# Values with high and low halves of the weights in one matmul for heads 0 to 10, and another order on ScalarE, VectorE and GpSimd

## The chip, the cores and the metric

One core of one Trainium2 chip runs the kernel. TensorE (matmuls and transposes), VectorE, ScalarE, GpSimd and SyncE (which only issues transfers here) each run a stream of instructions of their own, in order, and meet at semaphores. The metric is the device time of one execution in microseconds (us).

## The reference

A graph attention layer and a gated feed-forward layer, each added to its input. What the change touches is the attention: 384 nodes, 16 heads of width 64.

```python
q2 = (q @ wiq.T + biq).reshape(N, H, D).transpose(1, 0, 2)
k2 = (k @ wik.T + bik).reshape(N, H, D).transpose(1, 0, 2)
v2 = (v @ wiv.T + biv).reshape(N, H, D).transpose(1, 0, 2)
mask = _build_mask(edge_index, edge_type, edge_type_weights, x.dtype)
scores = jnp.einsum('hnd,hmd->hnm', q2, k2) * scale + mask[None]
attn = jax.nn.softmax(scores, axis=-1)
out = jnp.einsum('hnm,hmd->hnd', attn, v2)
out = out.transpose(1, 0, 2).reshape(N, OUT_F)
return out @ wo.T + bo
```

Before it stand a layer normalisation and the projections q, k and v; behind it the second normalisation and the feed-forward layer with quantised activations and weights.

## The kernel before

**Numbers in two parts.** Every large product is made in a format in which TensorE reads a reduced form of float32. To keep precision each operand x is held as a high part (x copied into the format) and a low part (x minus the high part), and a product is three matmuls into one accumulator: high by high, high by low, low by high. The helper `three` (lines 506 to 510) issues them, so the matmuls of nearly all products carry the lines 508, 509 and 510. ScalarE makes the high part (`high_part`, line 826, for weights; L949, L954, L884 for activations), and VectorE or GpSimd the low part (L1025, L414, L1242, L1248, L1161).

**Stages.** Seven products of eight weight units each run one after the other: V, V2, Q, Q2, K, K2, WO. A unit is 128x1024 weights, loaded by SyncE into a ring of four buffers `raw`, split into `w_hi` and `w_lo` in a ring of the same length. The units of K2 are still being computed while attention has begun, one half unit per slot. The products of V2 are kept as `v2_hi` and `v2_lo`, node rows by 1024 columns, two heads to every 128 columns (L918, L1194).

**Attention** runs in 16 slots, one per head, as a pipeline whose order is written out by hand in each engine's stream. In slot s:

- TensorE (loop at lines 696 to 707): half a unit of K2 (slots 0 to 10; twelve matmuls) or blocks of the output product (`first_rows`, slots 11 to 15); `turn_probs(s)`, nine transposes of the normalised probabilities of head s (L637); `scores(s + 2)`, six matmuls (L611, L612); `values(s - 1)`, three chunks of nodes by three matmuls (lines 641 to 652). `turn_probs(s)` waits for `pT_ready` of the slot before (its banks) and for `probs_ready`; `values(s - 1)` waits for `o_ready` of head s - 2 (its bank) and for `pT_ready`.
- ScalarE (lines 957 to 966): `k2_head` in even slots to 10 (two instructions, L884), `probs_head(s)` (pT_hi, L949), `exponentials(s + 2)` (three, L891, each waits for `scored`), `high_part` of a weight unit in slots 1, 3, 5, 7 and 8 to 11 (L826), `output_head(s - 1)` (o_hi, L954).
- VectorE (lines 1252 to 1261): `k2_tail` (two, L1161), `masked_max(s + 2)` (three, L1112: scores from PSUM plus mask, with the row maximum), `probs_tail(s)` (pT_lo, L1242), `inverse_sums(s + 2)` (three, L1121), `output_tail(s - 1)` (o_lo, L1248).
- GpSimd (lines 484 to 488): `normalise(s + 2)` (three, L476), then `low_part` of a weight unit (L414).
- SyncE copies k2_hi and k2_lo to the other half of the partitions (L317, L320) and loads the units of WO.

The names pT_hi and pT_lo are the two parts of the transposed probabilities; o_hi and o_lo those of the attention's output, which take over the tile `q2`, so that the trace names them q. In the trace the values' matmuls read "pT_hi,v_hi", "pT_lo,v_hi" and "pT_hi,v_lo". For an even head the output is 64 partitions wide, for an odd head 128, of which the upper 64 are used.

Of the kernel before, what the change touches and what calls it, by code (L numbers as in the profile page):

```python
# [5 lines left out]
P = 128  # L6
# [9 lines left out]
RING = 4  # L16
# [22 lines left out]
def gnn_ffn(nc, x, weights, bias_cols, bo, edge_cols, edge_rows, type_weights, clips, w_gate_up, w_down, layers, out):  # L39
# [14 lines left out]
    with ExitStack() as ctx:  # L54
        def sb(name, shape, dt, stack=ctx):
            return stack.enter_context(nc.sbuf_tensor(name, shape, dt))
# [82 lines left out]
        with ExitStack() as late:  # L139
            ffn_out = sb("ffn_out", [P, NT, F], F32, late)  # L140
            hqT = sb("hqT", [P, IT, N], BF16, late)
        v2_hi = sb("v2_hi", [P, NT, F], F32R)
        v2_lo = sb("v2_lo", [P, NT, F], F32R)

        with ExitStack() as attention:
            pT_hi = [sb(f"pT_hi{b}", [P, NT, N], F32R, attention) for b in range(2)]
# [123 lines left out]
        def turns_to(j):  # L270

            return sum(2 if kind == "gate_up" else 4 for kind, _ in FFN_JOBS[:j + 1])

        def unit(p, i):

# [2 lines left out]
        def k2_of_slot(s):  # L278

            return s // 2 + 2 if s % 2 == 0 and s // 2 + 2 < KT else None  # L280

        def split_in_slot(s):

            if s < 8:
                return unit(K2, 4) + s // 2 if s % 2 else None
            return unit(WO, s - 8) if s < 8 + RING else None
# [90 lines left out]
        def _(pool):  # L377
# [93 lines left out]
            pool.sem_inc(mask_ready, 1)  # L471

            def normalise(h):
                for m in range(NT):
                    pool.wait_ge(inv_ready, NT * h + m + 1)
                    pool.tensor_scalar(probs[h % 2][:, m, :], probs[h % 2][:, m, :], row_inv[:, h % 2, m:m + 1], 1.0,  # L476
                                       ALU.mult, ALU.mult).then_inc(probs_ready, 1)

# [3 lines left out]
            normalise(0)  # L482
            normalise(1)
            for s in range(HEADS):
                if s + 2 < HEADS:
                    normalise(s + 2)
                if split_in_slot(s) is not None:
                    low_part(split_in_slot(s))

            pool.wait_ge(scored, NT * HEADS)  # L490
# [14 lines left out]
        def _(pe):  # L505
# [134 lines left out]

            def values(h):

                first = h // 2 * 2 * D
                width = D * (1 + h % 2)
                if h:
                    pe.wait_ge(o_ready, h)
                pe.wait_ge(pT_ready, h + 1)
                for c in range(NT):
                    mm = three(bank[VALUES_BANK][0:width, 0:N], v2_hi[:, c, first:first + width],
                               v2_lo[:, c, first:first + width], pT_hi[h % 2][:, c, :], pT_lo[h % 2][:, c, :],  # L650
                               c == 0, c == NT - 1)
                mm.then_inc(values_done, 1)

            def output_block(h, m, k, u):
# [164 lines left out]
        def _(act):  # L819
# [89 lines left out]
            for i in range(KT):  # L909
                h = i // RING  # L910
                high_part(unit(V2, i) + AHEAD)
                if i % RING == RING - 1:
                    for m in range(NT):
                        if m < NT - 1:
                            act.wait_ge(v2_done, 2 * h + m + 1)
                        else:
                            act.wait_ge(unit_done, unit(V2, i) + 1)
                        act.activation(v2_hi[:, m, h * HALF:(h + 1) * HALF], bank[V2_BANKS[h][m]], ACT.Copy) \  # L918
                            .then_inc(v2_hi_ready, 1)
                if i == 3:  # L920
                    load_ffn(1)
# [33 lines left out]
                               bias=bias[a, BIAS[V2], h // 2:h // 2 + 1]).then_inc(o_hi_ready, 1)  # L955

            for s in range(HEADS):
                if k2_of_slot(s) is not None:
                    k2_head(k2_of_slot(s))
                probs_head(s)  # L960
                if s + 2 < HEADS:
                    exponentials(s + 2)
                if split_in_slot(s) is not None:
                    high_part(split_in_slot(s))
                if s:
                    output_head(s - 1)
            output_head(HEADS - 1)

# [40 lines left out]
        def _(dve):  # L1009
# [105 lines left out]

            def inverse_sums(h):

                b = h % 2
                for m in range(NT):
                    dve.wait_ge(exp_ready, NT * h + m + 1)  # L1120
                    dve.reciprocal(row_inv[:, b, m:m + 1], row_sum[:, b, m:m + 1]).then_inc(inv_ready, 1)  # L1121

            def pick(j):

# [47 lines left out]
            for i in range(KT):  # L1172
                h = i // RING
                low_part(unit(V2, i) + AHEAD)
                if i in (0, 2, 4):
                    if i == 0:
                        dve.wait_ge(norm_ready, NT - 1)
                        dve.wait_ge(bo_landed, 16)
                    dve.tensor_tensor(rows[:, i // 2, :], rows[:, i // 2, :], bo_all[:], ALU.add).then_inc(residual_ready, 1)
                if i == 0:  # L1180
                    dve.wait_ge(dead_ready, 1)
                    dve.tensor_scalar(alive[:], bank[4][:, 0:EC], -1.0, 1.0, ALU.mult, ALU.add).then_inc(alive_ready, 1)
                if i == 1:
                    dve.wait_ge(softplus_exp, 2)
                    step(dve.tensor_scalar(type_w[:, 4, :], type_w[:, 0, :], 0.0, None, ALU.max))
                    step(dve.tensor_tensor(type_w[:, 4, :], type_w[:, 4, :], type_w[:, 3, :], ALU.add))
                    step(dve.tensor_scalar(type_w[:, 4, :], type_w[:, 4, :], 1.0 / SCALE, None, ALU.mult))
                    step(dve.tensor_scalar(clip[:, 2, :], clip[:, 1, :], 1.0, None, ALU.add))
                    step(dve.reciprocal(clip[:, 3, :], clip[:, 2, :]))
                if i % RING == RING - 1:  # L1190
                    for m in range(NT):
                        s = slice(h * HALF, (h + 1) * HALF)
                        dve.wait_ge(v2_hi_ready, NT * h + m + 1)
                        dve.tensor_tensor(v2_lo[:, m, s], bank[V2_BANKS[h][m]], f32(v2_hi[:, m, s]), ALU.subtract) \  # L1194
                            .then_inc(v2_ready, 1)
                if i == 1:
                    round_ffn(0)
                if i == 5:
                    round_ffn(1)
# [43 lines left out]
                    .then_inc(pT_ready, 1)  # L1243

            def output_tail(h):
                a = HALVES[h % 2]
                dve.wait_ge(o_hi_ready, h + 1)
                dve.scalar_tensor_tensor(out=o_lo[a, h // 2, :], in0=bank[VALUES_BANK][a, 0:N],  # L1248
                                         scalar=bias[a, BIAS[V2], h // 2:h // 2 + 1], in1=f32(o_hi[a, h // 2, :]),
                                         op0=ALU.add, op1=ALU.subtract).then_inc(o_ready, 1)  # L1250

            for s in range(HEADS):
                if k2_of_slot(s) is not None:
                    k2_tail(k2_of_slot(s))
                if s + 2 < HEADS:
                    masked_max(s + 2)
                probs_tail(s)
                if s + 2 < HEADS:
                    inverse_sums(s + 2)
                if s:  # L1260
                    output_tail(s - 1)
            output_tail(HEADS - 1)

# [209 lines left out]
```

## Time and profile before

| | us |
|---|---|
| median of three executions | 338.30 (338.27 to 338.36) |
| the profiled execution | 338.34 |
| its span, first to last instruction | 336.6 |
| TensorE busy in the span | 322.8 |
| VectorE busy | 255.9 |
| ScalarE busy | 173.4 |
| GpSimd busy | 173.9 |

The profiled execution's own time is 0.04 us from the median, and its span leaves 1.7 us of it outside. Times in the rows below are microseconds from the start of the span. In a timeline a row has start, duration, engine, line, operation, what it writes and reads, how many instructions it merges and, in brackets, how long the engine had been idle before it and who ended that. A matmul's duration includes its way through the array; consecutive matmuls overlap, so the distance of their starts is what one costs. A window lists its bounds and length, then for PE, PEld (weight loads), DVE, ACT and POOL the busy time and the number of instructions, then the granted clock of TensorE as a share of full speed, and the transfers' share and rate.

### The profile page before, as it was taken

How to read it: one execution, taken by the hardware profiler on the slowest of the kernel's cores; microseconds unless marked ns; L12 is line 12 of the kernel's file. 1: busy time of each engine (PE TensorE's matmuls, PEld its weight loads, DVE VectorE, ACT ScalarE, POOL GpSimd, SP SyncE). 2: the span in 40 equal slices, each digit the busy share in tenths (PEclk: the TensorE clock that was granted, in tenths of full speed). 3: DMA queues.
4: the chain of work that ended last, by engine and by line, in shares of the span. 5: the costliest groups of instructions: out<-in, count | busy, mean ns of one | idle time of the engine just before them, and what ended most of it. 6: DMA issues, size and time to landing. Idle time of an engine off the chain costs nothing.

```text
span 336.6 us, 5282 instructions
## 1 busy us (share of the span) xinstructions
PE 322.8 (96%) x1901; PEld 297.2 (88%) x1901; DVE 255.9 (76%) x473; ACT 173.4 (52%) x285; POOL 173.9 (52%) x177
## 2 busy tenths in 40 slices
PE   4899999999999999999999999999999999999992
PEld 3799998888999999999999989999999878889760
DVE  4999999778477767857998477678668753768686
ACT  2934652333333355553335488778899853413620
POOL 5695686767677766600287346355567750110004
PEclk9999999999999999999999999999999999999997
DMA  7779545775828484698234640432254300000005
GB/s 270 282 262 342 214 125 183 180 261 125 302 75 216 184 249 135 190 279 298 69 123 137 184 129 2 109 111 65 47 148 135 126 0 2 1 0 2 2 0 187
DMA packets 28312, 48.37 MB, mean 144 GB/s; under 512 B 13712, under 2 KB 18688, under 8 KB 28288
## 3 DMA queue, kind: packets, MB, share of 16 engines
q1 hardware_dynamic: 23984, 40.92, 39.0%
q10 hardware_dynamic: 2096, 4.72, 4.2%
q0 software_dynamic: 2208, 2.42, 2.5%
q8 instruction: 15, 0.25, 0.3%
q14 instruction: 9, 0.07, 0.1%
HBM read 38.58 MB, written 3.96 MB: 126 GB/s over the span
## 4 chain that ended last, share of the span: by engine, by line
PE 84%; DVE 7%; ACT 5%; issue 1%; DMA 1%; DVEq 0%; ACTq 0%
PE psum L508 24%; PE psum L509 24%; PE psum L510 24%; PE psum L637 4%; PE psum L611 2%; PE psum L612 2%; ACT probs L891 2%; PE psum L772 1%; DVE pT_lo L1242 1%; PE psum L796 1%; DVE ffn_out L1411 1%; DMA rows<-x_rows 1%; DVE probs L1112 1%; DVE k_lo L1161 1%; ACT xT_hi L850 1%
## 5 line engine op out<-in xcount | busy, mean ns | idle before, releaser
L826 ACT ACTIVATE w_hi<-raw 128x1024 fp32r<-128x1024 f32 x56 | 58.6, 1054 | 17.6 <-PE psum L510 15.8
L450 POOL DMA_INDIRECT layer<-staged x48 | 54.9, 1144 | 24.5 <-issue 9.4
L414 POOL TENSOR_TENSOR w_lo<-raw,w_hi 128x1024 fp32r<-128x1024 f32 x20 | 50.4, 2525 | 29.8 <-ACT w_hi L826 27.7
L509 PE MATMUL psum<-xT_lo,w_hi 128*128 128x384 f32 x184 | 61.9, 336 | 0.0
L508 PE MATMUL psum<-xT_hi,w_hi 128*128 128x384 f32 x184 | 61.9, 336 | 0.0
L510 PE MATMUL psum<-xT_hi,w_lo 128*128 128x384 f32 x184 | 61.9, 336 | 0.0
L1025 DVE TENSOR_TENSOR w_lo<-raw,w_hi 128x1024 fp32r<-128x1024 f32 x36 | 45.8, 1275 | 7.0 <-ACT w_hi L826 6.8
L476 POOL TENSOR_SCALAR probs<-probs,row_inv 128x384 f32<-128x384 f32 x48 | 27.3, 587 | 38.1 <-DVE row_inv L1121 38.1
L878 ACT ACTIVATE yT_hi<-psum,bias 128x384 fp32r<-128x384 f32 x24 | 14.0, 583 | 56.9 <-PE psum L510 54.7
L508 PE MATMUL psum<-yT_hi,w_hi 128*128 128x384 f32 x128 | 43.1, 337 | 0.0
L510 PE MATMUL psum<-yT_hi,w_lo 128*128 128x384 f32 x128 | 43.1, 336 | 0.0
L509 PE MATMUL psum<-yT_lo,w_hi 128*128 128x384 f32 x128 | 43.0, 336 | 0.0
L509 PEld LDWEIGHTS psum<-xT_lo,w_hi 128*128 128x128 f32 x184 | 34.6, 188 | 0.0
L508 PEld LDWEIGHTS psum<-xT_hi,w_hi 128*128 128x128 f32 x184 | 34.6, 188 | 0.0
L510 PEld LDWEIGHTS psum<-xT_hi,w_lo 128*128 128x128 f32 x184 | 34.7, 188 | 0.0
L891 ACT ACTIVATE probs<-probs,neg_max 128x384 f32<-128x384 f32 x48 | 29.0, 606 | 2.6 <-DVE neg_max L1112 2.2
L1112 DVE CUSTOM_DVE_ANT_0 probs<-psum,mask 128x384 f32<-128x384 f32 x48 | 24.2, 553 | 6.8 <-PE psum L612 6.4
L466 POOL TENSOR_TENSOR mask<-mask,picked 128x1152 f32<-128x1152 f32 x4 | 14.4, 3600 | 24.6 <-DVE picked L1127 24.6
L508 PEld LDWEIGHTS psum<-yT_hi,w_hi 128*128 128x128 f32 x128 | 24.1, 188 | 0.4 <-DVE w_lo L1025 0.2
L510 PEld LDWEIGHTS psum<-yT_hi,w_lo 128*128 128x128 f32 x128 | 24.1, 188 | 0.0
L1242 DVE TENSOR_TENSOR pT_lo<-psum,pT_hi 128x1152 fp32r<-128x1152 f32 x16 | 21.6, 1353 | 3.2 <-ACT pT_hi L949 3.2
L509 PEld LDWEIGHTS psum<-yT_lo,w_hi 128*128 128x128 f32 x128 | 24.1, 188 | 0.0
(177 smaller groups left out, 687.7 us busy)
## 6 DMA issues: line engine op xcount, KB each, us to landing
raw<-weights SPq DMA_DIRECT2D x56, 512.0 KB, 4.3
ffn_raw<-w_gate_up ACTq DMA_DIRECT2D x6, 512.0 KB, 4.9
layer<-picked SPq DMA_DIRECT2D x3, 576.0 KB, 8.3
rows<-x_rows SPq DMA_DIRECT2D x3, 512.0 KB, 4.1
k_hi<-k_hi SPq DMA_DIRECT2D x16, 96.0 KB, 2.4
k_lo<-k_lo SPq DMA_DIRECT2D x16, 96.0 KB, 2.3
ffn_raw<-w_down ACTq DMA_DIRECT2D x4, 352.0 KB, 5.4
out_rows<-rows SPq DMA_DIRECT2D x5, 256.0 KB, 2.0
```

The lines of the kernel that those rows point to most:

```text
L414: pool.tensor_tensor(w_lo[:, r, :], raw[r][:], w_hi[:, r, :].bitcast(F32), ALU.subtract) \
L450: pool.indirect_dma_start(layers[g], bass.IndirectOffsetOnAxis(ap=staged[b][:, 0, g:g + 1], axis=0), staged[b][:, 1, g:g + 1], None).then_ ...
L466: pool.tensor_tensor(mask[:], mask[:], picked[j % 2][:], ALU.add).then_inc(picked_used, 1)
L476: pool.tensor_scalar(probs[h % 2][:, m, :], probs[h % 2][:, m, :], row_inv[:, h % 2, m:m + 1], 1.0, ALU.mult, ALU.mult).then_inc(probs_rea ...
L508: pe.matmul(out_ap, a_hi, b_hi, start=first, stop=False)
L509: pe.matmul(out_ap, a_hi, b_lo, start=False, stop=False)
L510: return pe.matmul(out_ap, a_lo, b_hi, start=False, stop=last)
L826: act.activation(w_hi[:, r, :], raw[r][:], ACT.Copy).then_inc(hi_split, 1)
L891: act.activation(probs[b][:, m, :], probs[b][:, m, :], ACT.Exp, bias=neg_max[:, b, m:m + 1], scale=-1.0, accum_out=row_sum[:, b, m:m + 1]) ...
L1025: dve.tensor_tensor(w_lo[:, r, :], raw[r][:], f32(w_hi[:, r, :]), ALU.subtract).then_inc(lo_split, 1)
L1112: dve.tensor_tensor_reduce(out=probs[b][:, m, :], in0=bank[m][:, 0:N], in1=mask[:, m, :], scale=-SCALE, scalar=3.0e38, op0=ALU.add, op1=AL ...
L1242: dve.tensor_tensor(pT_lo[h % 2][:], psum[:, 3:3 + NT, 0:N], f32(pT_hi[h % 2][:]), ALU.subtract) \
```

## The change

The values of a pair of heads are laid out in four quarters of 64 columns: high part of the even head, low part of the even head, low part of the odd head, high part of the odd head (`v2`, written with strided access patterns). For heads 0 to 10 (`SIDE_BY_SIDE`) `values` issues two matmuls per chunk in place of three: both parts of the weights stand side by side as 128 columns and are multiplied with pT_hi and with pT_lo. The product of the high part lands in the head's own 64 partitions, that of the low part in the other 64. VectorE's `output_tail` adds them: one more instruction with a wait on its own semaphore before it. The later heads keep three matmuls.

In slots 0 to 10 the orders become: ScalarE `high_part`, `k2_head`, `probs_head(s)`, `output_head(s - 1)`, `exponentials(s + 2)`; VectorE `k2_tail`, `probs_tail(s)`, `masked_max(s + 2)`, `output_tail(s - 1)`, `inverse_sums(s + 2)`; GpSimd `low_part` before `normalise`. `inverse_sums` is one reciprocal over three columns instead of three, in all slots, and waits for all three exponentials; `normalise` waits for it once. TensorE's order of blocks is unchanged.

```diff
-        v2_hi = sb("v2_hi", [P, NT, F], F32R)
-        v2_lo = sb("v2_lo", [P, NT, F], F32R)
+        v2 = sb("v2", [P, NT, KT, 4, D], F32R)
...
+        SIDE_BY_SIDE = range(11)
+        def by_head(ap):
+            return ap.rearrange("p (c e d) -> p c e d", e=2, d=D)
...
             def normalise(h):
+                pool.wait_ge(inv_ready, h + 1)
                 for m in range(NT):
-                    pool.wait_ge(inv_ready, NT * h + m + 1)
...
             for s in range(HEADS):
+                if s in SIDE_BY_SIDE and split_in_slot(s) is not None:
+                    low_part(split_in_slot(s))
                 if s + 2 < HEADS:
                     normalise(s + 2)
-                if split_in_slot(s) is not None:
+                if s not in SIDE_BY_SIDE and split_in_slot(s) is not None:
                     low_part(split_in_slot(s))
...
             def values(h):
-                first = h // 2 * 2 * D
-                width = D * (1 + h % 2)
+                e, pair = h % 2, h // 2
                 if h:
                     pe.wait_ge(o_ready, h)
                 pe.wait_ge(pT_ready, h + 1)
                 for c in range(NT):
-                    mm = three(bank[VALUES_BANK][0:width, 0:N], v2_hi[:, c, first:first + width],
-                               v2_lo[:, c, first:first + width], pT_hi[h % 2][:, c, :], pT_lo[h % 2][:, c, :],
-                               c == 0, c == NT - 1)
+                    quarters = v2[:, c, pair, :, :].rearrange("p q d -> p (q d)")
+                    if h in SIDE_BY_SIDE:
+                        both = quarters[:, 2 * e * D:2 * (e + 1) * D]
+                        pe.matmul(bank[VALUES_BANK][:, 0:N], both, pT_hi[e][:, c, :], start=c == 0, stop=False)
+                        mm = pe.matmul(bank[VALUES_BANK][:, 0:N], both, pT_lo[e][:, c, :], start=False, stop=c == NT - 1)
+                    else:
+                        high = quarters[:, 2 * D:4 * D] if e else quarters[:, 0:D]
+                        low = quarters[:, D:(2 + e) * D]
+                        mm = three(bank[VALUES_BANK][0:D * (1 + e), 0:N], high, low, pT_hi[e][:, c, :], pT_lo[e][:, c, :],
+                                   c == 0, c == NT - 1)
...
-                        act.activation(v2_hi[:, m, h * HALF:(h + 1) * HALF], bank[V2_BANKS[h][m]], ACT.Copy) \
+                        act.activation(v2[:, m, RING * h:RING * (h + 1), 0:4:3, :], by_head(bank[V2_BANKS[h][m]]), ACT.Copy) \
...
             for s in range(HEADS):
-                if k2_of_slot(s) is not None:
-                    k2_head(k2_of_slot(s))
-                probs_head(s)
-                if s + 2 < HEADS:
+                if s in SIDE_BY_SIDE:
+                    if split_in_slot(s) is not None:
+                        high_part(split_in_slot(s))
+                    if k2_of_slot(s) is not None:
+                        k2_head(k2_of_slot(s))
+                    probs_head(s)
+                    if s:
+                        output_head(s - 1)
                     exponentials(s + 2)
-                if split_in_slot(s) is not None:
-                    high_part(split_in_slot(s))
-                if s:
+                else:
+                    probs_head(s)
+                    if s + 2 < HEADS:
+                        exponentials(s + 2)
+                    if split_in_slot(s) is not None:
+                        high_part(split_in_slot(s))
                     output_head(s - 1)
...
             def inverse_sums(h):
-                b = h % 2
-                for m in range(NT):
-                    dve.wait_ge(exp_ready, NT * h + m + 1)
-                    dve.reciprocal(row_inv[:, b, m:m + 1], row_sum[:, b, m:m + 1]).then_inc(inv_ready, 1)
+                dve.wait_ge(exp_ready, NT * (h + 1))
+                dve.reciprocal(row_inv[:, h % 2, :], row_sum[:, h % 2, :]).then_inc(inv_ready, 1)
...
-                        dve.tensor_tensor(v2_lo[:, m, s], bank[V2_BANKS[h][m]], f32(v2_hi[:, m, s]), ALU.subtract) \
-                            .then_inc(v2_ready, 1)
+                        dve.tensor_tensor(v2[:, m, pairs, 1:3, :], by_head(bank[V2_BANKS[h][m]]),
+                                          f32(v2[:, m, pairs, 0:4:3, :]), ALU.subtract).then_inc(v2_ready, 1)
...
             def output_tail(h):
-                a = HALVES[h % 2]
+                a, other = HALVES[h % 2], HALVES[1 - h % 2]
+                rest = picked[1][a, h % 2, :]
                 dve.wait_ge(o_hi_ready, h + 1)
-                dve.scalar_tensor_tensor(out=o_lo[a, h // 2, :], in0=bank[VALUES_BANK][a, 0:N],
-                                         scalar=bias[a, BIAS[V2], h // 2:h // 2 + 1], in1=f32(o_hi[a, h // 2, :]),
-                                         op0=ALU.add, op1=ALU.subtract).then_inc(o_ready, 1)
+                ins = dve.scalar_tensor_tensor(out=rest if h in SIDE_BY_SIDE else o_lo[a, h // 2, :],
+                                               in0=bank[VALUES_BANK][a, 0:N], scalar=bias[a, BIAS[V2], h // 2:h // 2 + 1],
+                                               in1=f32(o_hi[a, h // 2, :]), op0=ALU.add, op1=ALU.subtract)
+                if h in SIDE_BY_SIDE:
+                    step(ins)
+                    ins = dve.tensor_tensor(o_lo[a, h // 2, :], bank[VALUES_BANK][other, 0:N], rest, ALU.add)
+                ins.then_inc(o_ready, 1)
             for s in range(HEADS):
                 if k2_of_slot(s) is not None:
                     k2_tail(k2_of_slot(s))
-                if s + 2 < HEADS:
+                if s in SIDE_BY_SIDE:
+                    probs_tail(s)
                     masked_max(s + 2)
-                probs_tail(s)
-                if s + 2 < HEADS:
+                    if s:
+                        output_tail(s - 1)
                     inverse_sums(s + 2)
-                if s:
+                else:
+                    if s + 2 < HEADS:
+                        masked_max(s + 2)
+                    probs_tail(s)
+                    if s + 2 < HEADS:
+                        inverse_sums(s + 2)
                     output_tail(s - 1)
             output_tail(HEADS - 1)
```

## Rows read from the trace of the kernel before

**Rows 1.** The page: span, and busy time of each engine.

```profile
span 336.6 us, 5282 instructions
PE 322.8 (96%) x1901; PEld 297.2 (88%) x1901; DVE 255.9 (76%) x473; ACT 173.4 (52%) x285; POOL 173.9 (52%) x177
```

**Rows 2.** Windows, slots 1 to 9: length, busy time by engine, clock.

```profile
201.39:252.41 51.02, 51.02 (x324) 49.01 (x325) 36.83 (x109) 42.21 (x86) 28.35 (x35) 1.00 0.29 79
```

**Rows 3.** Waits of slots 1 to 9: waiter, releaser, total, times, longest.

```profile
POOL probs L476 <- DVE row_inv L1121: 25.1, 10, 3.4
ACT pT_hi L949 <- PE psum L637: 7.2, 5, 1.6
```

**Rows 4.** Timeline of TensorE, one slot from its transposes to the next.

```profile
207.10 1.14 PE L637 MATMUL psum<-ident,probs 128*128 128x128 f32 x9
...
209.13 0.33 PE L508 MATMUL psum<-pT_hi,v_hi 128*128 128x384 f32 x1
...
210.69 0.34 PE L508 MATMUL psum<-yT_hi,w_hi 128*128 128x384 f32 x1
...
212.77 1.14 PE L637 MATMUL psum<-ident,probs 128*128 128x128 f32 x9
```

**Rows 5.** Groups by line and shape: busy us, mean ns; idle before.

```profile
L1194 DVE TENSOR_TENSOR v_lo<-psum,v_hi 128x512 fp32r<-128x512 f32 x6 | 4.2, 692 | 2.3 <-ACT v_hi L918 2.3
L1248 DVE SCALAR_TENSOR_TENSOR q<-psum,bias,q 64x384 fp32r<-64x384 f32 x16 | 9.8, 615 | 13.4 <-ACT q L954 13.4
```

**Rows 6.** Timeline: pT_hi of slot 0.

```profile
197.90 1.14 ACT L949 ACTIVATE pT_hi<-psum 128x1152 fp32r<-128x1152 f32 x1
```

**Rows 7.** Timeline of ScalarE and VectorE in slot 10.

```profile
252.61 1.18 ACT L884 ACTIVATE k_hi<-psum,bias 64x384 fp32r<-64x384 f32 x2 [0.19 <-PE psum L510]
...
253.81 1.14 ACT L949 ACTIVATE pT_hi<-psum 128x1152 fp32r<-128x1152 f32 x1
...
254.52 0.56 DVE L1112 CUSTOM_DVE_ANT_0 probs<-psum,mask 128x384 f32<-128x384 f32 x1
...
255.12 0.62 ACT L891 ACTIVATE probs<-probs,neg_max 128x384 f32<-128x384 f32 x1 [0.17 <-DVE neg_max L1112]
...
255.96 1.35 DVE L1242 TENSOR_TENSOR pT_lo<-psum,pT_hi 128x1152 fp32r<-128x1152 f32 x1
...
256.93 1.04 ACT L826 ACTIVATE w_hi<-raw 128x1024 fp32r<-128x1024 f32 x1
...
257.23 0.27 DVE L1121 RECIPROCAL row_inv<-row_sum 128x1 f32<-128x1 f32 x3
...
258.00 0.58 ACT L954 ACTIVATE q<-psum,bias 64x384 fp32r<-64x384 f32 x1
```

**Rows 8.** Timeline: pT_hi of slot 14 and the pT_lo that waits for it.

```profile
272.25 1.14 ACT L949 ACTIVATE pT_hi<-psum 128x1152 fp32r<-128x1152 f32 x1 [0.90 <-PE psum L637]
...
273.42 1.36 DVE L1242 TENSOR_TENSOR pT_lo<-psum,pT_hi 128x1152 fp32r<-128x1152 f32 x1 [1.42 <-ACT pT_hi L949]
```

**Rows 9.** Timeline: split of slot 11, o_hi of head 10, slot 12, next transposes.

```profile
261.68 1.04 ACT L826 ACTIVATE w_hi<-raw 128x1024 fp32r<-128x1024 f32 x1
...
262.62 0.56 ACT L954 ACTIVATE q<-psum,bias 64x384 fp32r<-64x384 f32 x1
...
263.22 0.61 DVE L1248 SCALAR_TENSOR_TENSOR q<-psum,bias,q 64x384 fp32r<-64x384 f32 x1 [0.97 <-ACT q L954]
...
263.76 0.54 DVE L1112 CUSTOM_DVE_ANT_0 probs<-psum,mask 128x384 f32<-128x384 f32 x1
...
265.19 1.34 DVE L1242 TENSOR_TENSOR pT_lo<-psum,pT_hi 128x1152 fp32r<-128x1152 f32 x1
...
266.58 1.20 PE L637 MATMUL psum<-ident,probs 128*128 128x128 f32 x9
```

**Rows 10.** Windows with gaps on TensorE, and the idle end.

```profile
310.00:312.00 2.00, 1.51 (x10) 0.67 (x7) 1.41 (x8) 1.99 (x3) 0.00 (x0) 1.00 0.00 0
...
333.00:336.60 3.60, 0.00 (x0) 0.00 (x0) 0.61 (x2) 0.00 (x0) 0.00 (x0) 0.50 0.71 255
```

More of the change, by code:

```diff
@@ L1191, in _ @@
                     for m in range(NT):
-                        s = slice(h * HALF, (h + 1) * HALF)
+                        pairs = slice(RING * h, RING * (h + 1))
                         dve.wait_ge(v2_hi_ready, NT * h + m + 1)
-                        dve.tensor_tensor(v2_lo[:, m, s], bank[V2_BANKS[h][m]], f32(v2_hi[:, m, s]), ALU.subtract) \
-                            .then_inc(v2_ready, 1)
+                        dve.tensor_tensor(v2[:, m, pairs, 1:3, :], by_head(bank[V2_BANKS[h][m]]),
+                                          f32(v2[:, m, pairs, 0:4:3, :]), ALU.subtract).then_inc(v2_ready, 1)
                 if i == 1:
```

## Prediction

> **What bounds the kernel now.** I read the page first: TensorE is busy for 322.8 of 336.6 us [rows 1]. An average says little about a stage, so I looked next at the windows. In slots 1 to 9 TensorE is busy for all of 51.02 us, while ScalarE has 42.21 and VectorE 36.83 [rows 2]. The waits of that stretch say the same: ScalarE waits 7.2 us for the transposes, in 5 slots [rows 3]. GpSimd idles 25.1 us for the reciprocals. So the stage is TensorE's today, but with only 17% of its time to spare on ScalarE, and the spare lies in the order of the work, which is what the change rewrites. The timeline gives the period: transposes start at 207.10 and again at 212.77, 5.67 us, and nine matmuls of `values` take 210.69 - 209.13 = 1.56, or 0.173 each [rows 4].
>
> **TensorE's part.** `values` of heads 0 to 10 loses 3 of 9 matmuls: 11 x 3 x 0.173 = 5.7 us, 0.52 per slot. A slot of TensorE then needs 5.67 - 0.52 = 5.15 us. This is a gain only if the other engines can go round in 5.15. The even heads' output becomes 128 wide instead of 64; an odd head is 128 wide already and costs the 0.173 above, so I take nothing for it.
>
> **The loop that the new order closes.** This is the part that decides. Before, VectorE made `masked_max(s+2)` while ScalarE was still copying pT_hi, so ScalarE could go from pT_hi straight on to the exponentials. Now VectorE takes pT_lo of slot s first, and `masked_max(s+2)` stands behind it. So in slot s: pT_hi (ScalarE), then pT_lo (VectorE), then the first masked maximum (VectorE), then three exponentials (ScalarE), then in ScalarE's own order the split and `k2_head` of slot s+1, then pT_hi of slot s+1. Each step needs the one before, by a semaphore or by the queue's order, so they add up whatever TensorE does:
>
> - from the start of pT_hi to the start of a waiting pT_lo: 273.42 - 272.25 = 1.17 [rows 8]
> - from pT_lo to the next VectorE instruction: 257.23 - 255.96 = 1.27 [rows 7]
> - from the first masked maximum to the exponential that waits for it: 255.12 - 254.52 = 0.60 [rows 7]
> - three exponentials: 256.93 - 255.12 = 1.81 [rows 7]. Together 4.85.
> - then a split, 262.62 - 261.68 = 0.94 [rows 9], or `k2_head`, 253.81 - 252.61 = 1.20 [rows 7], or both.
>
> `output_head` (0.58) costs nothing: it now lies between pT_hi and the exponentials, in the 1.87 us for which ScalarE waits for pT_lo and the maximum. With that cover gone it would cost its 0.58.
>
> Counted from pT_hi of slot 0 to that of slot 10, the ten steps end with: a split alone before slots 1, 3, 5, 7, 9 (5 x 5.79 = 28.95), `k2_head` alone before 2, 4, 6 (3 x 6.05 = 18.15), both before 8 and 10 (2 x 6.99 = 13.98). Sum 61.08. Before, the same way took 253.81 - 197.90 = 55.91 [rows 6, 7]. The difference is **+5.17 us**: where TensorE set 5.6 a slot, the loop sets 6.1, and TensorE's 5.15 disappears beneath it.
>
> **The way out of these slots.** From slot 11 the old order stands again. ScalarE goes from pT_hi of slot 10 by 4.85 to pT_hi of slot 11, then 1.16 for pT_hi (the maxima of head 13 come at 1.17 + 1.27 + 1.43 + 1.22 + 0.14 + 0.60 = 5.83, before these 6.01), exponentials 1.81, split 0.94, and reaches o_hi of head 10 after 8.76; before it was 262.62 - 253.81 = 8.81 [rows 7, 9], so -0.05. Behind o_hi VectorE makes `output_tail(10)`, three maxima and pT_lo of slot 12, for which the transposes wait (265.19 + 1.34 = 266.53, start 266.58 [rows 9]). VectorE idles 0.97 before that `output_tail`, so all behind it is on the path, and there the added instruction counts once: **+0.62**. Slots 12 to 15, the output product and the feed-forward layer keep their instructions and only move.
>
> **VectorE's addition.** The trace has no 64x384 sum of a PSUM and an SBUF tile. Its neighbours: the 128x512 subtraction takes 0.692 [rows 5] and the 128x1152 one 1.35 [rows 7], a slope of 1.03 ns per column, which gives 0.56 at 384; the 64x384 instruction with a scalar takes 0.615 [rows 5]; maxima of 384 columns follow one another at (265.19 - 263.76) / 3 = 0.48 [rows 9]. Bounds 0.45 and 0.70; I take 0.56 and 0.06 for the wait on the own semaphore, an estimate from 0.60 - 0.56, a completion seen from another engine. The Trainium skill, "VectorE: DVE Perf Modes", section "Two Vector instructions with no wait between them", lets a following instruction start before the former has finished unless it is held; the maxima show it (0.48 apart, 0.54 to 0.56 long). Behind a wait that overlap is lost, by that rule some 0.08 instead of my 0.06. In slots 1 to 10 the addition is hidden: VectorE's even slot is `k2_tail` 1.26, pT_lo 1.27, maxima 1.43, the pair 1.22, reciprocal 0.14 (an estimate: one third of 0.27 and room for a wait), 5.32 of 6.05. `values(s-1)` waits for `output_tail(s-2)`, which ends 1.17 + 1.27 + 1.43 + 1.22 = 5.09 after pT_hi of slot s-1; six matmuls later, near 6.3, o_hi may start, and ScalarE wants it at 5.79 + 1.16 = 6.95. So 0.6 us are spare there, and another 1.3 before the exponentials notice.
>
> **Edits with one answer.** v2 written in strides: 6 + 6 instructions (0.692 the low one) whose result the fourth unit of Q first needs; even doubled they add about 4 us behind some 12 us of Q's matmuls (three units of 24 x 0.173), nothing. GpSimd: the split first delays nothing, since `normalise(s+2)` waits for the reciprocal anyway (longest wait 3.4 [rows 3]); one reciprocal in place of three delays the first third of `normalise` by about 1.2, which ends near 7 us after pT_hi of slot s, while the transposes of slot s+2 come after 8.5. SyncE's loads follow the splits, which come earlier in their slots.
>
> **Sum.** 5.17 - 0.05 + 0.62 = +5.7 us on the profiled 338.34 (0.04 from the median): **344.1 us**.
>
> **Rivals.**
>
> *TensorE keeps the bound and the change does what it says.* Every slot drops to 5.15: 338.3 - 5.7 = 332.6. For it: TensorE is full today, and ScalarE's instructions alone (1.16 + 0.58 + 1.81 + 0.94 or 1.20) fill only 4.5 to 4.75. Against it: the order of the queues, which leaves ScalarE idle for 1.87 - 0.58 in every slot. The point from which it decides is a loop below 5.15, a full 0.95 less than the rows add up to. Chance 0.06.
>
> *The loop is shorter than I add it*, because overlaps of neighbours eat 0.5 per slot: no difference, 338.3. No row shows such an overlap in a chain of waits. Chance 0.04.
>
> *The VectorE pair joins the loop.* If it costs over 1.9 us more than 1.22, o_hi comes too late for the exponentials; each us beyond it costs 10 us in all. A pair of 3.6 would give 349. No row of this size takes over 0.7. Chance 0.02.
>
> *TensorE's clock falls.* TensorE will idle about 0.9 us a slot (6.1 - 5.15), and up to 2 us before slot 11, where both K2 and the first output blocks are done before pT_lo of slot 10. Today the granted clock is at 1.00 (2.4 GHz) throughout the slots, also in a window in which TensorE is busy 1.51 of 2.00 us; it is at 0.50 (1.2 GHz) only in the last 3.6 us, without any matmul [rows 10]. If one slot ran at the lower level, its 5.15 would be at most 10.3, 4.2 more than the loop hides: 348.3, two slots 352.5. The Trainium skill, "TensorE: Matmul & The Clock Gate", Part 1, says that idleness gates the clock to half, and that sustained work brings it back; by that rule alone the gaps of the new order could bring 348.3. The window above, at 1.00 with a quarter of it idle, speaks against it. Chance 0.04.
>
> **How the numbers follow.** The forecast has 0.84. Its own uncertainty: each handoff may be 0.06 off, ten slots, 0.6; the pair 0.1 to 0.2; half a slot more or less at the way out, where several waits lie within 0.3 of one another, 1.0. That gives 342.5 to 345.9; I widen it a little to 342.3 and 346.2, which leaves out the rivals. Faster by over 0.2% (what a measurement of this kernel can tell from no change): 0.06. Within 0.2%: 0.04. Slower: 0.90.
>
> **What would show it.** Right: pT_hi of slots 0 to 10 some 5.8 and 6.05 us apart in turn and 7.0 before slots 8 and 10; ScalarE idle over 1 us before the first exponential of a slot, released by the masked maximum; ScalarE no longer waiting for transposes; TensorE at about 86% in those slots, waiting for pT_lo, k2_lo or o_lo; 33 matmuls fewer. Wrong: a period near 5.15 with ScalarE waiting for L637, or `output_head` waiting for `values`, or a granted clock below 1.00 in the slots. It would also be wrong if the loop had a step that I read as serial and is not, above all the one from pT_lo to the maximum.

## The result, and the profile after

The changed kernel takes 344.51 us (344.30 to 344.71, five executions), the kernel before in the same session 338.27. The ratio is 1.0181, with a 95% interval from 1.0169 to 1.0193: **slower by 6.2 us**. The forecast was 344.1, with 342.3 to 346.2 around it.

The page of the changed kernel answers to [rows 1]:

```profile
span 342.8 us, 5194 instructions
PE 321.0 (94%) x1867; PEld 292.2 (85%) x1868; DVE 260.2 (76%) x452; ACT 172.7 (50%) x285; POOL 175.2 (51%) x177
L907 ACT ACTIVATE probs<-probs,neg_max 128x384 f32<-128x384 f32 x48 | 29.0, 606 | 17.7 <-DVE neg_max L1135 17.6
L1263 DVE TENSOR_TENSOR pT_lo<-psum,pT_hi 128x1152 fp32r<-128x1152 f32 x16 | 21.7, 1357 | 14.8 <-ACT pT_hi L965 14.8
```

No compute engine is much busier than before, yet all is longer. The last two lines, groups of instructions by line, say why: ScalarE idles 17.6 us ahead of exponentials until VectorE has the row maxima, and VectorE idles 14.8 us ahead of pT_lo until ScalarE has pT_hi. Two engines that wait for each other in turn are a loop. The waits of slots 1 to 9, which answer to [rows 3]:

```profile
POOL probs L484 <- DVE row_inv L1142: 29.1, 10, 4.6
ACT probs L907 <- DVE neg_max L1135: 12.4, 9, 1.4
DVE pT_lo L1263 <- ACT pT_hi L965: 10.5, 9, 1.8
...
PE psum L518 <- DVE k_lo L1182: 2.6, 4, 1.4
```

ScalarE's wait for the transposes, 7.2 us before, is gone from the list: TensorE is ahead of it now. One turn of the loop in the timeline, slot 4 (from 221.60) into slot 5, where [rows 7, 8] stood:

```profile
221.60 1.13 ACT L965 ACTIVATE pT_hi<-psum 128x1152 fp32r<-128x1152 f32 x1
...
222.77 1.36 DVE L1263 TENSOR_TENSOR pT_lo<-psum,pT_hi 128x1152 fp32r<-128x1152 f32 x1 [0.49 <-ACT pT_hi L965]
...
224.04 0.55 DVE L1135 CUSTOM_DVE_ANT_0 probs<-psum,mask 128x384 f32<-128x384 f32 x1
...
224.63 0.62 ACT L907 ACTIVATE probs<-probs,neg_max 128x384 f32<-128x384 f32 x1 [1.30 <-DVE neg_max L1135]
...
225.59 0.62 DVE L1270 SCALAR_TENSOR_TENSOR picked<-psum,bias,q 64x384 f32<-64x384 f32 x1
...
226.25 0.55 DVE L1275 TENSOR_TENSOR q<-psum,picked 64x384 fp32r<-64x384 f32 x1
226.44 1.04 ACT L842 ACTIVATE w_hi<-raw 128x1024 fp32r<-128x1024 f32 x1
226.83 0.18 DVE L1142 RECIPROCAL row_inv<-row_sum 128x3 f32<-128x3 f32 x1
227.51 1.14 ACT L965 ACTIVATE pT_hi<-psum 128x1152 fp32r<-128x1152 f32 x1
```

From pT_hi to pT_hi: 1.17 to pT_lo, 1.27 to the maximum, 0.59 to the exponential, 1.81 for the three, 1.07 for the split, 5.91 in all. Each of the two engines stands idle while the other does its part: ScalarE for 1.30 us before the exponentials, VectorE for 0.49 before pT_lo (1.68 in the next slot, which has no `k2_tail`).

The stage as a whole, by the starts of pT_hi in the timelines of ScalarE (slot 0, slot 10, slot 15):

| kernel | slot 0 | slot 10 | slot 15 | 0 to 10 | 10 to 15 |
|---|---|---|---|---|---|
| before | 197.90 | 253.81 | 276.07 | 55.91 | 22.26 |
| changed | 197.84 | 259.34 | 282.24 | 61.50 | 22.90 |

5.59 + 0.64 = 6.23, and the spans differ by 342.8 - 336.6 = 6.2. All of the loss lies here; nothing changed ahead of slot 0 or behind slot 15.

### The profile page after: what moved, and what is told of

It is laid out like the page before. It is cut to its first block, busy times and chain, and to the rows that moved or that the text cites. A ratio compares the mean times of both kernels' runs of the same rounds, so it can differ in the third digit from the quotient of the medians.

```text
span 342.8 us, 5194 instructions
## 1 busy us (share of the span) xinstructions
PE 321.0 (94%) x1867; PEld 292.2 (85%) x1868; DVE 260.2 (76%) x452; ACT 172.7 (50%) x285; POOL 175.2 (51%) x177
## 4 chain that ended last, share of the span: by engine, by line
PE 69%; ACT 16%; DVE 7%; issue 5%; DMA 1%; DVEq 0%
PE psum L518 20%; PE psum L520 20%; PE psum L519 20%; ACT probs L907 6%; ACT pT_hi L965 4%; ACT w_hi L842 2%; DVE probs L1135 2%; ACT k_hi L900 2%; PE psum L647 1%; PE psum L788 1%; PE psum L812 1%; DVE ffn_out L1443 1%; DMA rows<-x_rows 1%; DVE pT_lo L1263 1%; ACT xT_hi L866 1%
## 5 line engine op out<-in xcount | busy, mean ns | idle before, releaser
L458 POOL DMA_INDIRECT layer<-staged x48 | 56.0, 1167 | 23.3 <-issue 9.7
L842 ACT ACTIVATE w_hi<-raw 128x1024 fp32r<-128x1024 f32 x56 | 58.6, 1053 | 17.6 <-PE psum L520 15.8
L907 ACT ACTIVATE probs<-probs,neg_max 128x384 f32<-128x384 f32 x48 | 29.0, 606 | 17.7 <-DVE neg_max L1135 17.6
L1263 DVE TENSOR_TENSOR pT_lo<-psum,pT_hi 128x1152 fp32r<-128x1152 f32 x16 | 21.7, 1357 | 14.8 <-ACT pT_hi L965 14.8
```

The lines of the kernel that those rows point to most:

```text
L458: pool.indirect_dma_start(layers[g], bass.IndirectOffsetOnAxis(ap=staged[b][:, 0, g:g + 1], axis=0), staged[b][:, 1, g:g + 1], None).then_ ...
L842: act.activation(w_hi[:, r, :], raw[r][:], ACT.Copy).then_inc(hi_split, 1)
L907: act.activation(probs[b][:, m, :], probs[b][:, m, :], ACT.Exp, bias=neg_max[:, b, m:m + 1], scale=-1.0, accum_out=row_sum[:, b, m:m + 1]) ...
L1263: dve.tensor_tensor(pT_lo[h % 2][:], psum[:, 3:3 + NT, 0:N], f32(pT_hi[h % 2][:]), ALU.subtract) \
```

## The experiments

The theory is the loop: it exists because the maxima stand behind pT_lo. The rivals are the added sums on VectorE, which at some 0.6 us by eleven heads would also make 6 to 7 us, and ScalarE's order, with splits and k2 heads ahead of pT_hi.

**The maxima first.**

```diff
                 if s in SIDE_BY_SIDE:
-                    probs_tail(s)
                     masked_max(s + 2)
+                    probs_tail(s)
```

> The changed kernel with one swap: in slots 0 to 10 VectorE makes the masked maxima before pT_lo again, everything else as changed. Theory (loop pT_hi, pT_lo, maximum, exponentials, split or k2 head, pT_hi, because the maxima stand behind pT_lo): the loop is open, the slots go to TensorE's pace, pT_hi of slot 0 to that of slot 10 takes about 53.8 us instead of 61.5, the time is about 336.4 us, below the kernel before. Rival, the pair: eleven added sums at about 0.6 us each set the time (6.8 us less what is hidden), so the same work in another order stays near 344.5. Rival, the order on ScalarE: the split and the k2 head ahead of pT_hi delay the transposed probabilities, and the time stays at 343 or more, as ScalarE's order is unchanged.

Measured: 336.55 us, ratio to the kernel before 0.9949 (0.9932 to 0.9965). pT_hi runs from 197.98 to 251.60, 53.62 us. Two lines swapped take back 8 us and leave a kernel faster than before, with all eleven added sums and ScalarE's new order in place. Both rivals fall as causes of the loss by themselves. The window of slots 1 to 9 of this kernel shows TensorE full again but for half a us, and the waits from 208 to 250 us show what comes next, ScalarE's output head waiting for the values' matmuls:

```profile
202.69:251.60 48.91, 48.38 (x306) 47.18 (x305) 42.31 (x99) 42.95 (x88) 30.32 (x36) 1.00 0.30 87
```

```profile
POOL probs L484 <- DVE row_inv L1142: 18.6, 9, 4.1
ACT q L970 <- PE psum L662: 4.4, 7, 1.0
```

**Three matmuls and no added sum, in the new orders.**

```diff
-                    if h in SIDE_BY_SIDE:
+                    if False:
                         both = quarters[:, 2 * e * D:2 * (e + 1) * D]
...
-                ins = dve.scalar_tensor_tensor(out=rest if h in SIDE_BY_SIDE else o_lo[a, h // 2, :],
+                ins = dve.scalar_tensor_tensor(out=o_lo[a, h // 2, :],
...
-                if h in SIDE_BY_SIDE:
-                    step(ins)
-                    ins = dve.tensor_tensor(o_lo[a, h // 2, :], bank[VALUES_BANK][other, 0:N], rest, ALU.add)
```

> The changed kernel with the old values: three matmuls per chunk for all heads and one instruction in output_tail, but with all new orders and the new layout of v2. Theory (loop): neither TensorE's 33 matmuls nor the added sums are on the loop, so only the one exposed sum behind slot 10 goes: about 343.9 us, and 61.5 us from pT_hi of slot 0 to that of slot 10 as in the changed kernel. Rival, the pair: without the sums the time falls back to about 338.3. Rival, TensorE: with 5.67 us of matmuls per slot instead of 5.15 the time rises by up to 5.7 us to 350.

Measured: 343.81 us, ratio 1.0159 (1.0142 to 1.0176); pT_hi from 197.90 to 259.38, 61.48 us against 61.50. 33 matmuls more and 11 sums less move slots 0 to 10 by 0.02 us. Both are off the path there; the 0.70 us lie behind slot 10.

**Side by side values in the old orders.**

```diff
             for s in range(HEADS):
                 if k2_of_slot(s) is not None:
                     k2_tail(k2_of_slot(s))
...
+                if s + 2 < HEADS:
+                    masked_max(s + 2)
+                probs_tail(s)
+                if s + 2 < HEADS:
+                    inverse_sums(s + 2)
+                if s:
+                    output_tail(s - 1)
```

(and ScalarE's and GpSimd's loops as in the kernel before)

> The changed kernel's matmuls, layout, added sums and single reciprocal, but the old orders on ScalarE, VectorE and GpSimd in all slots. Theory (loop): no loop of pT_lo and the maxima, but the old order on ScalarE leaves little for the shorter slot: 55.1 us from pT_hi of slot 0 to slot 10 and about 1.5 us lost behind, 338.9 us in all, close to the kernel before. Rival, the pair: the eleven added sums are all here, so near 344.5. Rival, the change does what it says and the orders alone spoil it: 332.6.

Measured: 339.80 us, ratio 1.0041 (1.0027 to 1.0055); 0.9 above the expectation. pT_hi runs from 197.86 to 253.25, 55.39 us, and on to 277.59, 24.34 instead of 22.26. So the side by side values, with their sums and the single reciprocal, bring 0.5 us in slots 0 to 10 and lose 2.1 behind them. VectorE's timeline in a split slot shows why it brings so little:

```profile
225.05 0.56 DVE L1126 CUSTOM_DVE_ANT_0 probs<-psum,mask 128x384 f32<-128x384 f32 x1
...
226.49 1.35 DVE L1254 TENSOR_TENSOR pT_lo<-psum,pT_hi 128x1152 fp32r<-128x1152 f32 x1
227.81 0.18 DVE L1133 RECIPROCAL row_inv<-row_sum 128x3 f32<-128x3 f32 x1
229.23 0.61 DVE L1261 SCALAR_TENSOR_TENSOR picked<-psum,bias,q 64x384 f32<-64x384 f32 x1 [1.24 <-ACT q L968]
229.87 0.56 DVE L1266 TENSOR_TENSOR q<-psum,picked 64x384 fp32r<-64x384 f32 x1
230.46 1.27 DVE L1173 SCALAR_TENSOR_TENSOR k_lo<-psum,bias,k_hi 64x384 fp32r<-64x384 f32 x2
231.76 0.56 DVE L1126 CUSTOM_DVE_ANT_0 probs<-psum,mask 128x384 f32<-128x384 f32 x1
```

VectorE waits 1.24 us for the output head, which on ScalarE stands behind exponentials and split; then the pair and `k2_tail` stand ahead of the next maxima. That is another loop, over `output_tail`, and here the added sum is part of it. The run "the sum twice, in the old orders" tests this. Behind slot 10 the picture is the same: ScalarE waits 0.94, 0.71 and 0.57 us for the maxima in slots 10, 11 and 12, where the kernel before waits 0.17 in slot 10 and not at all in the next two.

**ScalarE's old order with VectorE's new one.**

```diff
                 if s in SIDE_BY_SIDE:
-                    if split_in_slot(s) is not None:
-                        high_part(split_in_slot(s))
                     if k2_of_slot(s) is not None:
                         k2_head(k2_of_slot(s))
                     probs_head(s)
+                    exponentials(s + 2)
+                    if split_in_slot(s) is not None:
+                        high_part(split_in_slot(s))
                     if s:
                         output_head(s - 1)
-                    exponentials(s + 2)
```

> The changed kernel with ScalarE's old order in slots 0 to 10 (k2 head, pT_hi, exponentials, split, output head), VectorE's new order kept. Theory (loop): the output head no longer lies in ScalarE's wait but behind the exponentials, so it joins the loop with 0.58 us a slot, and on top VectorE, which takes output_tail before it goes on to the next pT_lo, now waits for it: the way from pT_hi of slot 0 to slot 10 grows to about 67.4 us, the time to about 352.8. Rival, the order on ScalarE (splits ahead of pT_hi are the cost): the time falls to about 338 to 340. Rival, the pair: unchanged, 344.5.

Measured: 353.52 us, ratio 1.0455 (1.0433 to 1.0476); pT_hi from 198.07 to 265.46, 67.39 us. With the output head moved out of ScalarE's idle stretch the time is 9 us above the changed kernel's; the split is in the loop either way. Its place in the changed kernel was a cover, as the prediction had it, but the head's own 0.58 is not the whole of the rise: steps into odd slots, which here have no split behind the exponentials, take 5.95 us, not 4.85 + 0.58 = 5.43, mostly because VectorE waits for the output head before it goes on to `k2_tail` and pT_lo (pT_lo at 225.44, 1.56 after pT_hi at 223.88, instead of 1.17). And TensorE's granted clock, its share of full speed (2.4 GHz), fell in this run: it stands at 0.50 from 261 to 264 us, after TensorE had been idle for 2.16 us before 259.14, and again from 275 to 277, after 2.88 us idle before 273.63. The steps of pT_hi up to slot 10 are the same with it and without; the transposes of slot 12 took 1.75 us at that clock, and pT_hi waited 0.71 for them, which is about what the time lies above the expectation.

**The split inside the wait.**

```diff
                 if s in SIDE_BY_SIDE:
-                    if split_in_slot(s) is not None:
-                        high_part(split_in_slot(s))
...
                     if s:
                         output_head(s - 1)
+                    if split_in_slot(s) is not None:
+                        high_part(split_in_slot(s))
                     exponentials(s + 2)
```

> The changed kernel with the split of a weight unit moved on ScalarE in slots 0 to 10 from ahead of pT_hi to between the output head and the exponentials, where ScalarE waits for the masked maximum; VectorE's new order kept. Theory (loop): the split's 0.94 us leave the loop in slots 1, 3, 5, 7, 8, 9 and 10, seven times, since the wait of 1.3 us takes them in; 54.7 us from pT_hi of slot 0 to slot 10 and about 337.5 us. Rival, the orders act as a whole and VectorE's is the only one that counts: no change, 344.5. Rival, GpSimd: the later split delays its low part and the normalisation queued behind it, and the gain is eaten.

Measured: 338.00 us, ratio 0.9988 (0.9978 to 0.9997); pT_hi from 198.09 to 253.07, 54.98 us. Steps into odd slots fall from 5.91 to 4.96 (224.94 after 219.98), those into even slots, with no split, stay near 6.05. So between the exponentials and pT_hi the split is paid in full, and ahead of the exponentials it is nearly free (0.95 of its 1.07 us are gained). The changed kernel's slower time thus needs both the order on VectorE, which closes the loop, and what ScalarE has in it: without the split the loop still sets the pace (4.96 and 6.06 in turn), but a pace like the kernel before's.

**Maxima first, and exponentials before the output head.** The first experiment's swap and this:

```diff
                     probs_head(s)
+                    exponentials(s + 2)
                     if s:
                         output_head(s - 1)
-                    exponentials(s + 2)
```

> The changed kernel with two swaps in slots 0 to 10: VectorE makes the maxima before pT_lo, and ScalarE the exponentials before the output head. Theory: with the loop open and ScalarE no longer waiting for the values, the slots reach TensorE's 5.15 us in slots 2 to 7; 51.8 us from pT_hi of slot 0 to slot 10, about 334.5 us. Rival, VectorE is the next bound (5.3 us of work in an even slot): no better than the one swap, 336.5.

Measured: 334.57 us, ratio 0.9893 (0.9877 to 0.9910); pT_hi from 197.77 to 249.21, 51.44 us.

```profile
202.49:249.21 46.72, 46.72 (x301) 46.43 (x300) 42.25 (x99) 43.14 (x89) 29.20 (x34) 1.00 0.33 91
```

Nine slots in 46.72 us are 5.19 each, TensorE without a gap: the 5.15 that the rival "the change does what it says" had named. VectorE is at 42.25 of 46.72 and is not the bound. The rival's 332.6 us are not reached: slots 0 to 10 take 4.5 us less than before, not 5.7, and the way from slot 10 to slot 15 is 22.88 us instead of 22.26.

**The sum twice.**

```diff
                     ins = dve.tensor_tensor(o_lo[a, h // 2, :], bank[VALUES_BANK][other, 0:N], rest, ALU.add)
+                    step(ins)
+                    ins = dve.tensor_tensor(o_lo[a, h // 2, :], bank[VALUES_BANK][other, 0:N], rest, ALU.add)
```

> The changed kernel with the added sum of output_tail made twice for each of the eleven heads, with a wait between: 0.62 us more VectorE work per slot. Theory (loop): hidden in slots 1 to 10, on the path once, behind slot 10: about +0.6 us, 345.1. Rival, the pair is in the loop: up to 11 x 0.6 = 6.8 us more, 351.

Measured: 345.63 us, 1.1 above the changed kernel in an earlier session (ratios 1.0216 and 1.0181 to the kernel before). pT_hi runs from 197.81 to 259.28, 61.47 us: hidden there, as expected. Behind slot 10 it counts nearly twice. The exponentials of head 13 begin at 265.33 without a wait in the changed kernel; here they wait:

```profile
265.75 0.62 ACT L907 ACTIVATE probs<-probs,neg_max 128x384 f32<-128x384 f32 x1 [0.38 <-DVE neg_max L1135]
...
271.54 0.62 ACT L907 ACTIVATE probs<-probs,neg_max 128x384 f32<-128x384 f32 x1 [1.17 <-DVE neg_max L1135]
```

The prediction had the maxima of head 13 only 0.18 before ScalarE needs them (5.83 against 6.01). The second sum is made for head 9 as well, ahead of those maxima: it uses the margin up, and pT_hi of slot 12 comes 0.59 us later after slot 10 than in the changed kernel. Made for head 10, it costs another 0.51 by pT_hi of slot 13; the second wait above, 1.17, is 0.66 in the changed kernel.

**The sum twice, in the old orders.** The same two lines, added to the version with the old orders.

> The version with side by side values in the old orders (339.8 us), with the added sum made twice and a wait between. In the changed kernel the second sum cost 1.1 us. Theory: in the old orders VectorE's output_tail stands behind the exponentials and ahead of the next maxima, so the sum is in a loop of its own there (maxima, pT_lo, transposes, pT_hi, exponentials, split, output head, output_tail, k2 tail, maxima: two slots) and costs 0.6 us in every slot or second slot: between 3 and 6 us more, about 345.3. Rival: the added sum is hidden in slots 1 to 10 whatever the order, as in the changed kernel: about 341.

Measured: 345.66 us, ratio 1.0215 (1.0198 to 1.0232), 5.9 above the 339.80 of the version it doubles. (The two were run in different sessions, the kernel before at 338.23 and 338.38.) pT_hi runs from 198.00 to 257.30, 59.30 us against 55.39. The same instruction that costs nothing in ten slots of the changed kernel costs 3.9 us in these ten, and 1.8 more on the way to slot 15: in the old orders it lies in the loop over `output_tail`. The first exponential of slot 4, in the old orders with the sum made once:

```profile
221.22 0.62 ACT L905 ACTIVATE probs<-probs,neg_max 128x384 f32<-128x384 f32 x1 [0.94 <-DVE neg_max L1126]
```

and made twice:

```profile
222.87 0.62 ACT L905 ACTIVATE probs<-probs,neg_max 128x384 f32<-128x384 f32 x1 [1.53 <-DVE neg_max L1126]
```

The cost is not 0.6 in every slot: the steps go from 5.57 to 6.15 and 5.90 in turn. The price of the sum is set by the order around it.

**The swap alone in the kernel before.**

```diff
-                if s + 2 < HEADS:
-                    masked_max(s + 2)
-                probs_tail(s)
+                if s < 11:
+                    probs_tail(s)
+                    masked_max(s + 2)
+                else:
+                    if s + 2 < HEADS:
+                        masked_max(s + 2)
+                    probs_tail(s)
```

> The kernel before with one part of the change alone: in slots 0 to 10 VectorE makes pT_lo ahead of the masked maxima. Three matmuls, three reciprocals, ScalarE's and GpSimd's old orders. Theory (loop): pT_hi, pT_lo, maximum, three exponentials (4.85 us), then in ScalarE's old order the output head 0.58 and, into an even slot, split and k2 head: 5.4 us into an odd slot, 7.6 into an even one; 65.5 us from pT_hi of slot 0 to that of slot 10 instead of 55.9, the time about 349.3. Rival, the pair or the side by side values cost the time: no change, 338.3.

Measured: 349.98 us, ratio 1.0340 (1.0323 to 1.0357); pT_hi from 197.81 to 263.08, 65.27 us. ScalarE in slot 4:

```profile
223.09 1.14 ACT L949 ACTIVATE pT_hi<-psum 128x1152 fp32r<-128x1152 f32 x1
226.12 0.62 ACT L891 ACTIVATE probs<-probs,neg_max 128x384 f32<-128x384 f32 x1 [1.90 <-DVE neg_max L1112]
...
228.06 0.58 ACT L954 ACTIVATE q<-psum,bias 64x384 fp32r<-64x384 f32 x1
228.66 1.13 ACT L949 ACTIVATE pT_hi<-psum 128x1152 fp32r<-128x1152 f32 x1
...
275.38 1.14 ACT L949 ACTIVATE pT_hi<-psum 128x1152 fp32r<-128x1152 f32 x1 [1.20 <-PE psum L637]
```

Without any other part of the change, the order pT_lo before maxima alone makes the loop, 5.57 us here, and 7.44 into the next even slot (236.10 after 228.66), where 5.4 and 7.6 were expected. This is the cause, shown by adding it and by taking it away. The last row, pT_hi of slot 12, shows a second effect. TensorE had been idle for 2.34 us before 270.29, and its granted clock stands at 0.50 from 272 to 275 us. The transposes of slot 12 take 2.06 us there instead of 1.1 to 1.2, and pT_hi waits 1.20 for them. This lies behind slot 10 and is no part of the 65.27; it is of the size of the 0.7 us by which the time lies above the expectation.

**All sixteen heads side by side.** The version of the two swaps, and:

```diff
-                    if h in SIDE_BY_SIDE:
+                    if h < HEADS:
...
                 else:
+                    if split_in_slot(s) is not None:
+                        high_part(split_in_slot(s))
                     probs_head(s)
                     if s + 2 < HEADS:
                         exponentials(s + 2)
-                    if split_in_slot(s) is not None:
-                        high_part(split_in_slot(s))
                     output_head(s - 1)
```

> The version of the two swaps, with the side by side values for all 16 heads and, in slot 11, the split ahead of pT_hi. In slots 11 to 15 ScalarE keeps exponentials before the output head. Theory: slots 13 and 14 are TensorE's (three matmuls fewer each), the last heads' matmuls come off one by one; 5 x 0.52 = 2.6 us less work, of which some 1.8 come through: about 332.9 us. Rival: behind slot 10 the chain over output_tail and pT_lo sets the pace, every added sum costs there 0.6 us and the time is that of the two swaps or above, 334.5 to 336.

Measured: 332.93 us, ratio 0.9840 (0.9824 to 0.9857). This beats both kernels, by 5.4 us the one before. pT_hi runs from 197.94 over 249.37 to 271.30: 51.43 and 21.93 us.

## Why the prediction was right, and which terms were off

**The loop.** Its place, its members and its cause are as predicted. The sum of ten steps was 61.08 and the trace has 61.50. The term that was too small is the split: 0.94, read where an output head follows it [rows 9]. Followed by pT_hi it takes 1.07 (227.51 - 226.44), so the steps into slots 3, 5, 7 and 9 are 5.91 and not 5.79; only the one into slot 1, where the split took 0.95, is 5.81. [Rows 7] held the longer value too, 258.00 - 256.93 = 1.07. Against that, steps into slots 2, 4 and 6 came out 0.01 to 0.04 under 6.05.

**The way out.** Predicted 11.38 - 0.05 + 0.62 = 11.95 from pT_hi of slot 10 to pT_lo of slot 12, measured 271.34 - 259.34 = 12.00. Two misses cancel in it by luck: from pT_hi of slot 10 to that of slot 11 it is 4.96 and not 4.85, and from there to the exponentials 1.03 and not 1.16. The pair lasts 225.59 to 226.83, 1.24 with the way to the reciprocal, against 1.22; for an even head it is 1.12 (219.44 to 220.56). Its first instruction occupies VectorE for 226.25 - 225.59 = 0.66 (0.64 for an even head): the full 0.62 and more, with no overlap, while the maxima without a wait start 0.48 apart. The Trainium skill ("VectorE: DVE Perf Modes", "Two Vector instructions with no wait between them") says that a held instruction starts only when every earlier one has finished, and holds one whose input starts in another group of 32 partitions than what was read last from that memory; the trace agrees. The sum reads the other half of the values' bank and also stands behind a wait, so the trace does not tell which of the two took the overlap. The reciprocal, which reads from partition 0, starts 0.58 after the sum of an odd head, whose input from SBUF starts at partition 64, and 0.48 after that of an even one. The statement that the sum counts once held for this sum (0.70 by the run without it), but not for the next: with 0.18 us to spare at one more place, a second one counted 1.1. (The range's three terms are at most 1.8 us together, which gives 342.3 at the lower end; the 342.5 given there is a slip.)

**The rivals.** TensorE's 5.15 were real, but lay under the loop; in the two-swap version they come out as 5.19. (What spoke for this rival, ScalarE's instructions at 4.5 to 4.75 us a slot, leaves out slots 8 and 10, where split and `k2_head` stand together and make 5.69.) The clock did not fall in this kernel: the window from pT_hi of slot 1 to that of slot 10 reads

```profile
203.65:259.34 55.69, 50.74 (x300) 45.24 (x298) 41.82 (x99) 42.85 (x90) 30.77 (x37) 1.00 0.27 76
```

with the longest gap on TensorE at 1.4 us. The Trainium skill ("TensorE: Matmul & The Clock Gate", Part 1) has idleness gate the clock to half. This trace does not show it; two of the experiments do, with TensorE idle for 2.2 to 2.9 us just before. So this rival was a real one: behind the gaps of this kernel the clock stayed at 1.00, behind three longer ones it fell. It did not behind every long one: in the version with ScalarE's old order TensorE was idle for 2.16 us before 210.54 as well, and the clock stayed at 1.00. TensorE is busy 50.74 of 55.69, 91%, where I had said 86%: a busy row includes the way through the array, so short gaps between starts do not show as idle.

**Hidden parts.** The wider outputs, the strides in v2, GpSimd's order and the single reciprocal had been costed at nothing. For the wider outputs the trace shows it: the matmuls of an even head, 128 wide, still start 0.17 apart (215.18, 215.35, 215.53 for head 2). For the others, the version with three matmuls but the new layout and orders is at the loop's length to 0.02 us, and the spans add up without them; none was tested by itself. The gap on TensorE before slot 11, up to 2 us in the prediction, was 1.3, ahead of the first output block, not of the transposes.

## What to carry to other kernels

Before an order on two in-order engines is changed, write down the cycle: which instruction of the one waits for which of the other, and back, through the queues' own order, and add its steps. Where the sum was above the busiest engine's time per turn, as here, the sum was the time, and work taken off the busiest engine brought nothing. Look also at how long it leaves TensorE idle at a stretch: in two of the versions above its granted clock halved after such a stretch. Put work that nothing waits for into the stretch where an engine of the cycle must wait anyway; here the same instruction was nearly free there and paid in full a place further on.

## What the runs showed of the hardware that I had not expected

The distance from a ScalarE instruction to the next one depends on the successor. The 128x1024 split takes 0.94 or 0.95 us to its successor in ten rows and 1.07 in the other six of the slots of the kernel before and the changed one. The longer value stands where the successor reads PSUM from another partition (0 or 64) than ScalarE's PSUM read before it: pT_hi after the output head of an odd head, and the output head of an odd head after pT_hi. The shorter stands where both read from the same, as for the split of slot 1. No run tests whether this is the reason. And a values' matmul that starts behind a wait shows 0.44 instead of 0.34 us, with the next start 0.28 instead of 0.17 later (257.48 and 257.76 in the changed kernel), so that each such gap costs 0.1 us more than its idle time.
